# Graph attention: the zero rows of the spread table in small pieces, paced by the gathers

**Profile.** One profiled execution on the slowest core, in us unless ns is written; L12 is line 12 of the kernel. 1 busy time (PEld: TensorE's weight loads), 2 busy tenths in 40 slices (PEclk: granted clock), 3 DMA queues, 4 the chain that ended last, 5 costly groups with the idle time before them and its releaser, 6 DMA issues. The chain is left out here.

```text
span 16186.7 us, 282603 instructions
## 1 busy us (share of the span) xinstructions
PE 10104.5 (62%) x108602; PEld 7448.8 (46%) x108602; DVE 8145.2 (50%) x11319; ACT 4961.3 (31%) x9502; POOL 7022.6 (43%) x6941
## 2 busy tenths in 40 slices
PE   2444444444444444399995676666676676659999
PEld 2333333333333333399993333333333333349999
DVE  4454454545444544577783333333333333368778
ACT  1333333333333333366661000000000000026666
POOL 5444444444444444322265444444444444433223
PEclk8555555555555555599997777777777777779999
DMA  4222222222222222399993111111111111149998
GB/s 85 69 69 67 69 69 68 72 66 70 68 69 69 71 67 69 111 355 348 345 348 79 47 47 47 47 47 47 47 47 47 47 47 47 47 162 352 343 343 328
DMA packets 959125, 1957.99 MB, mean 121 GB/s; under 512 B 315235, under 2 KB 556857, under 8 KB 958641
## 3 DMA queue, kind: packets, MB, share of 16 engines
q1 hardware_dynamic: 592057, 1673.80, 28.2%
q0 software_dynamic: 223488, 179.16, 6.1%
q10 hardware_dynamic: 143480, 103.76, 2.3%
HBM read 1577.86 MB, written 381.48 MB: 121 GB/s over the span
## 5 line engine op out<-in xcount | busy, mean ns | idle before, releaser
L208 POOL DMA_INDIRECT edge_rows<-table,edge_list x3136 | 2965.8, 946 | 3308.9 <-ACT edge_list L874 2334.9
L1693 POOL DMA_INDIRECT judge_edges_src_rows<-table,judge_ring x2752 | 2605.0, 947 | 2968.4 <-DVE judge_edges_src_feat L1843 2158.3
L759 PE MATMUL attend_and_count_counts<-attend_and_count_hot_hi,attend_and_count_hot_lo 128*128 128x98 bf16 x15680 | 1588.8, 278 | 1709.3 <-ACT attend_and_count_stage L886 1028.7
L786 DVE TENSOR_TENSOR attend_and_count_hot_hi<-attend_and_count_p_ramp,attend_and_count_key_hi 128x3136 bf16<-128x3136 bf16 x490 | 872.4, 1780 | 2700.7 <-ACT attend_and_count_key_lo L855 1962.5
L759 PEld LDWEIGHTS attend_and_count_counts<-attend_and_count_hot_hi,attend_and_count_hot_lo 128*128 128x128 bf16 x15680 | 1201.9, 132 | 2097.8 <-ACT attend_and_count_stage L886 1207.6
L1542 POOL DMA_INDIRECT x_sb<-slot_sums,last_slot x588 | 918.0, 1561 | 2510.7 <-DMA slot_sums<-propagate_norm_whole 1239.0
L886 ACT CAST attend_and_count_stage<-attend_and_count_counts 128x392 uint8<-128x392 f32 x3920 | 1603.1, 521 | 884.5 <-remote 660.0
L1922 ACT ACTIVATE judge_edges_hidden<-judge_edges_p_hid,judge_edges_b 128x512 f32<-128x512 f32 x392 | 247.8, 683 | 5150.2 <-PE judge_edges_p_hid L1777 3851.2
L1800 PE MATMUL judge_edges_p_pick<-judge_edges_x_split,judge_edges_low_hot 128*128 128x384 bf16 (+1 forms) x9216 | 1621.1, 334 | 209.9 <-issue 166.9
L1849 DVE SCALAR_TENSOR_TENSOR judge_edges_chosen<-ramp_lo,judge_edges_src_high,judge_edges_p_pick 128x416 f32<-128x416 bf16 x384 | 224.5, 625 | 2986.5 <-remote 2981.1
L1800 PEld LDWEIGHTS judge_edges_p_pick<-judge_edges_x_split,judge_edges_low_hot 128*128 128x128 bf16 x9216 | 906.5, 99 | 974.8 <-issue 321.9
(11 more groups left out here) (301 smaller groups left out, 16525.1 us busy)
## 6 DMA issues: line engine op xcount, KB each, us to landing
propagate_mean_raw<-matrix SPq DMA_DIRECT2D x372, 1568.0 KB
propagate_norm_raw<-matrix SPq DMA_DIRECT2D x372, 1568.0 KB
matrix<-attend_and_count_stage SPq DMA_DIRECT2D x245, 784.0 KB
scan<-attend_and_count_out SPq DMA_DIRECT2D x196, 272.0 KB
edge_rows<-table,edge_list POOLq DMA_INDIRECT x3136
inject<-attend_and_count_zeros SPq DMA_DIRECT2D x49, 1024.0 KB
judge_edges_dst_rows<-inject SPq DMA_DIRECT2D x195, 256.0 KB
judge_edges_attr_rows<-in_edge_attr_dram SPq DMA_DIRECT2D x195, 256.0 KB
```

Of the source, the lines that this page charges most:

```text
L208: nc.gpsimd.indirect_dma_start(out=S.edge_rows[:, u, g, j, :], out_offset=None, in_=D.table0[:, :], in_offset=rows_of(S.edge_list[:, u, g, ...
L759: last = nc.tensor.matmul(counts[:, bank, NH * k:NH * k + NH], hot_lo[:, u, slot, :], hot_hi[:, u, slot, :], start=True, stop=True)
L786: nc.vector.tensor_tensor(hots[:, u].rearrange("p v (h t) -> p v h t", t=2), ramp.rearrange("p (h t) -> p h t", t=2).unsqueeze(1).to_broad ...
L1693: nc.gpsimd.indirect_dma_start(out=src_rows[:, u, lane, :], out_offset=None, in_=D.table2[:, :], in_offset=rows_of(ring[:, u, lane:lane + ...
```

**Starting point.**

| what | value |
|---|---|
| median of 3 runs | 11627.77 us (11627.21 to 11630.22) |
| the profiled execution: its own time, by its span | 16186.7 us |
| PE / DVE / ACT / POOL busy, share of that span | 62% / 50% / 31% / 43% |
| window 430 to 6680 us (the attention): POOL busy | 2937.63 us of 6250 |
| same window: DVE, PE, ACT busy | 3112.96, 2751.07, 2370.18 us |
| same window: granted TensorE clock, DMA share, rate | 0.55, 0.23, 68 GB/s |

**Task.**

```python
def _gna_forward(feat, src, dst, w1_W, w1_b, w2_W, w2_b, a):
    h_src, h_dst = feat[src], feat[dst]
    aij = (h_dst - h_src) @ (w2_W.T @ a[0]) + jnp.dot(a[0], w2_b)
    ss = h_src @ w2_W.T + w2_b
    m = jax.ops.segment_max(aij, dst, num_segments=n)
    aexp = jnp.exp(aij - m[dst])
    alpha = aexp / jax.ops.segment_sum(aexp, dst, num_segments=n)[dst]
    return jax.ops.segment_sum(alpha[:, None] * ss, dst, num_segments=n) + feat @ w1_W.T + w1_b
...
x = _layernorm(x + attention(x)); x = _layernorm(x + three rounds of mean propagation)
x = _layernorm(x + edge network with segment_max); x = _layernorm(x + three rounds of normalised propagation)
```

**Change tried.** The zeros of a step are written in eight DMAs of 32 KB instead of one of 1 MB per turn. Four come before the step's last sub-block of counts in SyncE's program and four after it, ahead of the wait for the step's output. Piece k waits until GpSimd has issued gather 2k + 1 of the 16 of the step three ahead; the gathers get a second semaphore for that, counted on the engine. The wait is left out where there is no such step.

```diff
-                                         in_offset=rows_of(S.edge_list[:, u, g, j:j + 1])).then_inc(S.edges_gathered[u], 16)
+                                         in_offset=rows_of(S.edge_list[:, u, g, j:j + 1]), engine_sem=S.edges_asked[u]).then_inc(S.edges_gathered[u], 16)
...
-    zeros = sb("zeros", [P, EACH * FEAT], f32)
+    PIECES = 8
+    PIECE_ROWS = GROUPS * CHUNK // PIECES
+    zeros = sb("zeros", [P, PIECE_ROWS // P * FEAT], f32)
...
+            def zero_rows(i, t, pieces):
+
+                ahead_t, turns_on = (t + 3) % ATTEND_STEPS, (t + 3) // ATTEND_STEPS
+                _, later_u, later_n = step_of(i + turns_on, ahead_t)
+                is_gathered = not isinstance(i, int) or i + turns_on < TURNS
+                for k in pieces:
+                    if is_gathered:
+                        sp.wait_ge(S.edges_asked[later_u], later_n * EACH + (EACH // PIECES * k + 1))
+                    first = i * (ATTEND_STEPS * GROUPS * CHUNK) + (t * GROUPS * CHUNK + k * PIECE_ROWS)
+                    sp.dma_start(D.inject[bass.ds(first, PIECE_ROWS), :].rearrange("(p r) f -> p (r f)", p=P),
+                                 zeros[:]).then_inc(inject_zeroed, 16)
+
             def one_turn(i):
-                rows_of_turn = ATTEND_STEPS * GROUPS * CHUNK
-                sp.dma_start(D.inject[bass.ds(i * rows_of_turn, rows_of_turn), :]
-                             .rearrange("(p t r) f -> p t (r f)", p=P, t=ATTEND_STEPS),
-                             zeros[:].unsqueeze(1).to_broadcast([P, ATTEND_STEPS, EACH * FEAT])).then_inc(inject_zeroed, 16)
                 for t in range(ATTEND_STEPS):
-                    for m in share_of(i, t):
+                    half = PIECES // 2
+                    for place, m in enumerate(share_of(i, t)):
+                        if place == len(share_of(i, t)) - 1:
+                            zero_rows(i, t, range(half))
                         if m % 2:
...
                     c, u, n = step_of(i, t)
+                    zero_rows(i, t, range(half if share_of(i, t) else 0, PIECES))
                     sp.wait_ge(emptied, c + 1)
...
-            sp.wait_ge(inject_zeroed, 16 * TURNS)
+            sp.wait_ge(inject_zeroed, 16 * PIECES * ATTEND_STEPS * TURNS)
...
+                S.edges_asked = [sem(f"attend_rows{u}_asked") for u in range(2)]
```

**Forecast.** GpSimd's issue of gathers was taken to bound the attention; with room for small writes and buffered stores, the terms summed close to zero, with a little to win from the removed burst: 11,610 us, range 11,480 to 11,740.

**Effect.** Run time stayed within half a per cent, up by 0.17%.

The changed kernel takes 11655.22 us (median of 14 runs, 11640.52 to 11666.79), the kernel before 11630.89 us (14 runs, 11624.58 to 11641.28). The ratio is 1.0017, 95% interval 1.001 to 1.0024: slower by 24 us.

The account below looks back on a forecast made before the run.

Parts of the forecast that it names:

- That GpSimd's issue of gathers bounds the attention: Attention: 16 gathers of 0.946 us, about 0.30 us behind each, make a 19.9 us step; 196 steps make 3.9 ms.
- two long waits: GpSimd's waits in the profiled execution: 2334.9 us for ScalarE's list, 2158.3 us for VectorE in the judging; nearly none when timed.
- the overlong execution's 1098.6 us of ScalarE's waits before its output copies: Attention: 1098.6 of 3000 us, fitting a store not yet landed, said to belong mostly to the profiled execution.
- That the gathers leave room for the small pieces of zeros: DMA engines in attention: 1,024 packets at 78 ns cost the 16 engines 5.0 us of a 19.9 us step; room enough.
- With a little to win where the burst still held a store back: Queue of matrix and output stores: removing the 1,024 KB burst per turn wins a little; total forecast 11,610 us.
- Two steps of buffer cover most of that: Output stores in attention: they start later because SyncE follows GpSimd, but two steps of buffer cover most; sum close to zero.
- the strongest way to the other side: Attention: a held output or pair store delays ScalarE's next list 1 us in each of 196 steps: 11,820 us; slower: 0.28.
- the gathers that the prediction took as untouched: GpSimd in attention: the change removes no gathers and adds only a semaphore update; later landing within a step costs nothing.

**Why the prediction was wrong.**

**That GpSimd's issue of gathers bounds the attention: right.** The prediction subtracted two long waits from the span of an overlong trace and got 11693.5 us for a kernel that takes 11628. In traces of ordinary length GpSimd issues all 3,136 gathers back to back, 1.25 us apart but for a short pause in every 112, and waits 24.5 us in all for ScalarE's list instead of 2334.9. That the overlong execution's 1098.6 us of ScalarE's waits before its output copies, put down to late stores, are not there in an ordinary one was right as well: the same copies wait 942.3 us there, but for TensorE's result.

**That the gathers leave room for the small pieces of zeros: right for the transfers, though one term was far off.** The prediction priced a packet at the queue's mean of 78 ns, which it called too high for short ones, and so 5.0 us of engine time per step. Measured, 190,688 more packets in 3,820 us raised the queue's share from 20.4% to 22.7% of 16 engines, 0.023 x 16 x 3820 us / 190,688 = 7 ns each, about 0.5 us per step. Only a part of that belongs to the runs' length: with as many pieces of 2 KB runs the queue's share is 22.0%, with 256 B runs 22.6 to 23.1%. The Trainium skill, "DMA: Bandwidth & Descriptors", section Specifications, wants at least 512 B for full rate and says that shorter transfers are read, modified and written. The trace agrees that short runs cost more engine time for the same bytes, but only by 0.6 to 1.1 points. Whether they are read first no run shows: the profile's total of bytes read from HBM is 1577.86 MB in every trace, whatever the runs' length.

**"With a little to win where the burst still held a store back": this step failed.** It made the forecast 18 us faster, and the kernel is 19 to 24 us slower. In a GpSimd-bound stage the burst held back no store that anything waited for: the traces of the kernel before show no wait of ScalarE for a store between 430 and 4250 us, and none of GpSimd for a list that is longer than the ordinary 0.3 us between two gathers. What taking the burst away won seems to lie in the gathers themselves, though no trace names the burst as the reason: they took 5.4 us less in all on one chip (2984.1 us against 2989.5), and the waits cost more than that. Without SyncE's waits for the gathers, the same 1,568 small pieces took 0.9998 of the time before (interval 0.9989 to 1.0007): taking the burst away is worth about a tenth of a per cent at the most.

**"Two steps of buffer cover most of that", said of the later output stores: the buffer that ran out was another one.** SyncE sends in the order of its program. Tied to gathers three steps ahead, which GpSimd issues about a step later than the results are ready, it sends every store about a step late. The output buffers bear it: ScalarE waits for no output store. The three buffers of edge counts, whose stores SyncE sends too, do not: in each turn of four steps ScalarE once needs a buffer whose store SyncE still holds back, and waits 4 us, 46 times, 185 to 200 us in all.

**The main cause of the slowdown is that SyncE waits for the gathers of the step three ahead.** The change as it stands measured 1.0017 and, in a second group of runs, 1.0015; without its waits 0.9998; with the waits on the step two ahead, everything else equal, 1.0003, 13.5 us under the change in the same group. The second semaphore by itself measured 1.0. The traces show two costs of the waits.

The first is the lateness. It is not what the strongest way to the other side priced (a late store that delays the next list by 1 us in each of 196 steps): ScalarE has slack, so a late ScalarE does not stop the gathers, and 185 us of its waits vanish behind them. They are paid once, at the end, where ScalarE packs the last rows 20.5 us after the last gather instead of 15.2, and the next stage begins 46.4 to 47.1 us after it instead of 40.8 to 41.1, in each trace with waits three steps ahead and in none without: 5 to 6 us.

The second lies in the gathers that the prediction took as untouched. Their 27 pauses make 71.3 to 73.4 us in each trace in which the pieces wait for them, two steps ahead or three, and 60.0 to 67.5 in each trace in which none does; on one chip 71.6 against 63.0.

**What stays open** is the rest. On one chip the 8.7 us of the pauses and the 5.4 at the end, less the 5.4 that the gathers won, make 8.6 us in the attention; of the timed loss of 19 to 24 us that leaves 10 to 15. The traces spread what remains over stages that the change does not touch, by amounts that two traces of the kernel before also differ by. A single trace of the change with two steps ahead is as long as one of the change (11631.4 and 11632.6 us), against the timed medians. With 2 KB runs, the waits kept, the long pauses and the late end are there (71.3 and 46.4 us), but the time was 1.0004 (0.9995 to 1.0013), so that short runs may have a part in the rest together with the waits. No run here separates these, and none shows why the waits lengthen the pauses.

**What to carry to other kernels.**

A queue that sends in program order makes all its transfers as late as its latest wait: before a wait for another engine goes into it, follow each buffer that a store behind it frees to its next use, not the largest or the nearest buffer alone. When one engine is bound without gaps, waits of the others are not a prize but slack, and what they lose in every step is paid only where the bound engine stops. The bound engine itself has to be looked at between its instructions too: here, on one chip, its gathers took no more time, and the pauses between them 8.7 us more. Before a trace is used for a sum, compare its span with the timed runs; waits read from a longer execution can be off by two orders of magnitude, while busy times of the same instructions hold.

**What the runs showed of the hardware.**

A short packet behind a running queue is much cheaper than the queue's mean suggests: 190,688 more packets, mostly 256 B writes from SBUF to HBM, added 7 ns of engine time each, where the mean packet of the queue before (289.51 MB / 157,733 = 1,835 B) took 0.204 x 16 x 3820 us / 157,733 = 79 ns. Eight 32 KB pieces of 128 runs and of 16 runs loaded the engines nearly alike (22.7% and 22.0%).

GpSimd's gathers pause once in every 112 gathers, some 143 us. The median pause is 2.0 us in the kernel before and without the waits, and 2.65 us when SyncE's pieces wait for the gathers. In the window only one packet of instruction loading was seen, so that is not what it waits for; no run shows what does.
